# Loading the latents' norm weight first and scaling the content weights two rotations later

**Profiler page.** How to read it: one execution, slowest core, us unless ns; L and a number is a source line. 1 busy time by engine, 2 the same in 40 slices (tenths; PEclk the granted TensorE clock), 3 DMA queues, 4 the chain that set the end, 5 groups by cost and what they waited for, 6 DMA issues and landing times. The chain is left out here.

```text
span 937.9 us, 17383 instructions
## 1 busy us (share of the span) xinstructions
PE 843.3 (90%) x6404; PEld 614.1 (65%) x6404; DVE 761.3 (81%) x1068; ACT 442.5 (47%) x891; POOL 416.0 (44%) x409
## 2 busy tenths in 40 slices
PE   2687888888898888887999999999999999999987
PEld 2576777777777777655566666666666766667653
DVE  5566777877888878655999999999967889988884
ACT  3335656656666656645333333343354534444420
POOL 3657777767777777723554554445520000000000
PEclk9779999999999999999999999999999999999999
DMA  6345544444454454430072000000000000000000
GB/s 164 98 138 174 140 138 141 143 139 140 135 143 139 139 141 141 138 107 2 1 190 39 1 1 0 1 1 1 1 1 1 1 12 12 12 3 9 12 11 23
DMA packets 50990, 66.46 MB, mean 71 GB/s; under 512 B 6745, under 2 KB 39865, under 8 KB 50777
## 3 DMA queue, kind: packets, MB, share of 16 engines
q1 hardware_dynamic: 50010, 65.08, 24.8%
q10 hardware_dynamic: 896, 0.26, 0.2%
HBM read 42.12 MB, written 23.07 MB: 69 GB/s over the span
## 5 line engine op out<-in xcount | busy, mean ns | idle before, releaser
L477 POOL TENSOR_TENSOR e<-e,rden_d 128x1024 f32<-128x1024 f32 x64 | 122.6, 1916 | 119.3 <-DVE rden_d L834 119.3
L616 ACT ACTIVATE pt<-score 128x768 f32<-128x768 f32 x128 | 103.4, 808 | 114.6 <-PE score L1163 104.4
L899 DVE TENSOR_REDUCE mx<-score 128x6 f16<-128x768 f32 x128 | 122.8, 959 | 24.1 <-PE score L1179 23.3
L916 DVE TENSOR_TENSOR prod<-sums,rope 128x512 f32<-128x512 f32 x128 | 87.9, 687 | 52.1 <-PE sums L1148 50.1
L1108 PE MATMUL sums<-e,xn 128*128 128x512 f32 x256 | 121.1, 595 | 1.1 <-DVE raw L870 0.8
L599 ACT ACTIVATE e<-score 128x1024 f32<-128x1024 f32 x64 | 65.5, 1023 | 98.5 <-PE score L1093 98.5
L494 POOL TENSOR_SCALAR_AFFINE_SELECT pt<-pt 128x512 f32<-128x512 f32 x128 | 81.3, 636 | 59.0 <-ACT pt L616 59.0
L1175 PE MATMUL score<-mask,identb 128*128 128x256 bf16 x256 | 72.5, 283 | 26.2 <-DVE mx L899 22.6
L511 POOL TENSOR_TENSOR rl<-rot,rh 128x512 f16<-128x512 f32 x64 | 74.3, 1161 | 45.4 <-DMA rope_d<-rl 38.1
L1163 PE MATMUL score<-qs,ks 128*128 128x128 f16 x768 | 64.5, 220 | 26.4 <-DMA qs<-mT 25.1
L503 POOL TENSOR_TENSOR rot<-prod 128x512 f32<-128x512 f32 x64 | 81.6, 1275 | 1.7 <-DVE prod L916 1.7
(11 more groups left out here) (228 smaller groups left out, 2044.5 us busy)
## 6 DMA issues: line engine op xcount, KB each, us to landing
ks<-rope_d SPq DMA_DIRECT2D x96, 128.0 KB
qs<-rope_d SPq DMA_DIRECT2D x96, 128.0 KB
rope_d<-rh SPq DMA_DIRECT2D x64, 128.0 KB
rope_d<-rl SPq DMA_DIRECT2D x64, 128.0 KB
ks<-content_d SPq DMA_DIRECT2D x96, 32.0 KB
qs<-content_d SPq DMA_DIRECT2D x96, 32.0 KB
content_d<-ch SPq DMA_DIRECT2D x16, 128.0 KB, 4.3
content_d<-cl SPq DMA_DIRECT2D x16, 128.0 KB, 6.0
```

The source lines that it names most:

```text
L477: pool.tensor_tensor(w, w, rden_d[:, u % 2, :].unsqueeze(2) .broadcast_to([128, HALF_E, SLOTS]), ALU.mult).then_inc(scaled, 1)
L616: act.activation(pt[:, (u // 2) % 2, at:at + 2, :], score[:, 0:2, 0:384], ACT.Exp, scale=SCALE).then_inc(exp_done, 1)
L899: dve.tensor_reduce(mx[:, half, :, at:at + 3:2].rearrange("p b e -> p e b"), score[:, 2:4, 0:384].rearrange("p e (b t) -> p e b t", b=3), ...
L916: dve.tensor_tensor(prod[side][:, c % 2], proj_of(9 * b + m).rearrange("p (a t) -> p a t", a=2), rope[:, :, :], ALU.mult).then_inc(proj_re ...
```

**Old kernel.**

- median of three runs: 943.28 us
- profiled execution's own time: 939.64 us
- its span: 937.9 us
- PE busy: 843.3 us (90%)
- DVE busy: 761.3 us (81%)
- ACT busy: 442.5 us (47%)
- POOL busy: 416.0 us (44%)
- PE busy from 10 to 18 us: 0.00 us
- DVE busy from 10 to 18 us: 4.47 us

**Task.**

```python
kv_c = x @ W_kv                                   # 128 -> 32, the latents of keys and values
kv_c = kv_c * rsqrt(mean(kv_c * kv_c) + 1e-6) * g_kv   # g_kv: 32 numbers
q_c = x @ W_q                                     # 128 -> 64
k_content = heads(kv_c @ W_kdec, 8)               # 16 heads of 8
v = heads(kv_c @ W_vdec, 8)
q_content = heads(q_c @ W_qdec, 8)
k_rope = rope(heads(x @ W_krope, 32)); q_rope = rope(heads(q_c @ W_qrope, 32))
q = concat(q_content, q_rope); k = concat(k_content, k_rope)
scores = where(causal, q @ k.T * 40 ** -0.5, -inf)
out = (softmax(scores) @ v).reshape(...) @ W_o
```

**Modification.** ScalarE issues the four loads of `g_kv` before the four of W_kdec and W_vdec, and before its first two casts; they were behind both. VectorE calls `keys_content` in slot 5 of step -2, behind `queries_content`, and no longer at the end of step -3, ahead of `xTl`; `queries_content` moves from slot 3 to slot 5 of step -2. The two calls stand behind the rotation of that slot. The raw weights lie in `prod[1]`, first written in slot 6, instead of `prod[0]`, first written in slot 4. The signal `weights_ready` moves to the end of `keys_content`. Nothing is computed differently.

```diff
-        early = prod[0][:, :, :, :].rearrange("p a b t -> p (a b t)")
+        early = prod[1][:, :, :, :].rearrange("p a b t -> p (a b t)")
...
                 for i in range(4):
+                    act.dma_start(gain[32 * i:32 * i + 32, :], g_kv).then_inc(few_loaded, 16)
+                for i in range(4):
                     act.dma_start(craw[32 * i:32 * i + 32, 1:3, :], w_kcv).then_inc(few_loaded, 16)
                 act.wait_ge(first_loaded, 32)
                 act.activation(wlh[:, 0:QR], wqkv[:, 0:QR], ACT.Copy)
                 act.activation(wlh[:, QR:], wqkv[:, :], ACT.Copy).then_inc(latents_cast, 1)
-                for i in range(4):
-                    act.dma_start(gain[32 * i:32 * i + 32, :], g_kv).then_inc(few_loaded, 16)
...
                     for r in (32, 96):
-                        dve.tensor_tensor(wkcv[r:r + 32, :, :], cgain[r:r + 32, :, :],
-                                          wkcv[r:r + 32, :, :].bitcast(F32), ALU.subtract)
+                        ins = dve.tensor_tensor(wkcv[r:r + 32, :, :], cgain[r:r + 32, :, :],
+                                                wkcv[r:r + 32, :, :].bitcast(F32), ALU.subtract)
+                    ins.then_inc(weights_ready, 1)
+                    dve.wait_ge(weights_ready, 1)
...
                     for c in range(2):
-                        ins = dve.tensor_tensor(content_order(wqcl)[:, :, :, :, c],
...
-                    ins.then_inc(weights_ready, 1)
-                    dve.wait_ge(weights_ready, 1)
+                        dve.tensor_tensor(content_order(wqcl)[:, :, :, :, c],
...
-                        if s == 3 and k == -2:
+                        if s == 5 and k == -2:
                             queries_content()
+                            keys_content()
...
                                           ALU.subtract).then_inc(latents_ready, 1)
-                        keys_content()
                 steps(step)
```

More of the change, by code:

```diff
@@ L816, in queries_content @@
                     for c in range(2):
-                        ins = dve.tensor_tensor(content_order(wqcl)[:, :, :, :, c],
-                                                content_raw[:, :, :, :, c],
-                                                content_order(wqch)[:, :, :, :, c].bitcast(F32),
-                                                ALU.subtract)
-                    ins.then_inc(weights_ready, 1)
-                    dve.wait_ge(weights_ready, 1)
+                        dve.tensor_tensor(content_order(wqcl)[:, :, :, :, c],
+                                          content_raw[:, :, :, :, c],
+                                          content_order(wqch)[:, :, :, :, c].bitcast(F32),
+                                          ALU.subtract)
                 dve.memset(pairs(ks[0]), MINUS_ONES).then_inc(filled, 1)
```

**Forecast.** VectorE's prologue queue was taken to bound the start: the projection comes 2.6 us earlier, up to 4.8 us with short scalings; 3.7 us was taken and carried to the end, giving 939.6 us, range 936.5 to 942.8.

**Effect.** Run time went down by 0.52%.

The changed kernel took 939.03 us, the median of 12 runs (934.0 to 941.58), beside 943.17 us for the kernel before (12 runs, 940.6 to 945.15). The ratio is 0.9948, 95% interval 0.9933 to 0.9964: 0.52% of 943.17 us is 4.9 us, and the interval runs from 3.4 to 6.3 us. The profiled execution's span fell from 937.9 to 934.8 us.

What follows compares the result with a forecast made beforehand.

Steps and rivals of the forecast that it cites:

- what stood in whose way: Prologue, VectorE's queue: it waits 5.89 us for the norm's weight while TensorE idles; xTl can start 7.4 us earlier.
- the moved work: VectorE, prologue: the content-weight work, 4.35 us, is not gone and now stands in front of the third rotation.
- The sum: VectorE's operations from 15.4 us to 24.3 us; the content projection then starts at 24.4 us, 2.6 us earlier.
- the middle of the two: Gain taken as 3.7 us, between 2.6 us and up to 4.8 us if the scalings turn short.
- The cause, suspected then: VectorE's four scalings took 3.13 us while GpSimd's fills ran; behind the fills they may be short.
- 5.5 us at most: GpSimd's inverse root, at 22.03 us before, can start only after its fill ends at 16.52 us.
- the scaling had to be got out of the way: VectorE's queue, prologue: with the scaling out of the way, xTl can start near 10.4 us, 7.4 us earlier.
- the later steps would carry the lead: After the prologue: the 3.7 us gain reaches the end, each step waiting for the one before; DMA idle 20 to 27 us.
- The slower way: TensorE gets the low clock longer: 6 us more work at half speed costs 3 us, about 946 us; slower 0.06.

**Why the prediction was right, and which step of it was not.**

**The main cause.** In the prologue VectorE stood 5.89 us before the scaling of the content weights, until the norm's weight landed at 13.44 us. The scaling then met two fills on GpSimd and took 3.13 us instead of 0.78 us. Behind the whole work on these weights, in the same queue, waited the low part of the transposed input, and behind that TensorE. The change starts that low part at 9.42 us instead of 17.79, and the first content projection at 21.85 us instead of 27.04, 5.19 us earlier. The kernel became 0.52% faster (interval 0.36 to 0.67%), some 4.9 us.

**Forecast and measurement.** The forecast was 939.6 us, a gain of 3.7 us with 936.5 to 942.8 as the range; the median was 939.03 us.

**Right: what stood in whose way.** The prediction read from the trace that VectorE's queue held TensorE up, that `xTl` could follow its input at once, and that VectorE's own queue would then limit the content projection. So it came: from 13.39 us until the last rotation ends at 21.59 us VectorE has no idle stretch that the trace ascribes to a wait, and TensorE waits 3.66 us for that rotation.

**Mis-sized: the moved work.** The sum put 4.35 us for the scaling, cast and split in front of the third rotation, and so had the projection at 24.4 us, 2.6 us earlier; if the scalings became short it gave 4.8 us, without a duration for them, and took the middle of the two. They did become short: the whole took 1.99 us (16.82 to 18.81), 2.36 us less. The cause, suspected then, was shown later. With GpSimd's fills moved off that stretch of the kernel before, the same four scalings took 0.78 us, and another small operation, the `TENSOR_SCALAR` that writes `var` (two elements a row), went from 0.17 to 1.83 us where the fills now ran. The Trainium skill's page "SBUF — State Buffer", section "Who interferes with whom", states that `tensor_scalar` can run in a mode in which it and GpSimd exclude each other from a shared pair of ports, and that the later one blocks until the first is done. These traces agree: the slowed work ends where a fill ends (16.57 us for a fill's 16.52 us in the kernel before, 15.24 for 15.22 in the changed one).

**Missing from the sum: two terms.** First, four issues on ScalarE's queue (1.94 us) stood between its first casts and its normalisation. Moved ahead, they let the normalisation start at 7.28 us, where with the loads alone put back behind the casts it started at 8.23. At the projection this was worth 0.49 us. ScalarE's other casts came earlier with it: VectorE was through the latents' low part at 13.82 us and not at 15.4. Second, a new collision: `skv`, VectorE's scaling of the latents' sums of squares (two elements a row), now fell under GpSimd's last fill and took 1.39 us instead of 0.17, so the rotations behind it came 1.22 us later. That these two terms, 1.58 us one way and 1.22 us the other, nearly cancelled was luck. GpSimd's inverse root, next behind that fill, started at 15.39 us, 6.64 us earlier than before. The prediction had allowed it 5.5 us at most, because it left the fill where it was; the fill waits for a cast of ScalarE and moved ahead from 16.52 to 15.22 us at its end.

**Wrong: that the scaling had to be got out of the way.** The prediction counted the gain as what comes from moving the scaling behind `xTl`, and gave the order of the loads no term of its own. With the load order alone changed, and the scaling left in front, the projection started at 22.17 us and the kernel took 0.9962 of the time before (0.9944 to 0.9980). With the move alone it started at 22.34 us and the kernel took 0.9964 (0.9947 to 0.9981). Both together gave 21.85 us and 0.9948 (0.9933 to 0.9964). The intervals overlap, so the runs do not show that both are better than one; the start of the projection, in one trace each, is 0.32 and 0.49 us earlier with both. The load order alone cut VectorE's wait from 5.89 to 3.21 us and let the scaling run ahead of the fills, in 0.79 us instead of 3.13: 5.02 us in all. The move takes the low part of the transposed input further ahead, to 9.42 us instead of 12.77, but puts the scaling's work and the slowed `skv` between it and the projection, and of the 3.35 us between the two kernels 0.32 is left.

**The way to the end.** That the later steps would carry the lead was argued from the order of the steps. It was then tested: with the scaling done four times in the changed kernel, the projection started at 28.52 us, 6.67 us later than in the changed kernel, and the time rose from 0.9948 to 1.0023 of the kernel before, about 7.1 us. But the projection is not the last gate of the prologue. TensorE's next products wait for the copy of the projection's result (`cf`), and ScalarE makes this copy 1.3 us after it starts a cast (`rh`) for which it waits on GpSimd, in the kernel before and in all that were run. GpSimd's sum that feeds the cast comes right behind its root of `var`, the statistics that VectorE makes ahead of its third rotation. `var` starts at 24.56 us before and at 19.65 after, 4.91 us earlier, and so does the copy. So VectorE's queue is the gate, as forecast, but TensorE's next products hang on it by way of GpSimd and ScalarE, and not by the start of the projection. The leads over the kernel before, each from one trace, beside the gain in time from all runs (us, 95% interval; minus is later or slower):

| kernel | at the projection | at the copy, sequence 0 | at the copy, sequence 15 | gain in time |
|---|---|---|---|---|
| the change | 5.19 | 4.91 | 5.24 | 4.9 (3.4 to 6.3) |
| load order alone | 4.87 | 5.01 | 0.15 | 3.6 (1.9 to 5.3) |
| move alone | 4.70 | 4.41 | 4.19 | 3.4 (1.8 to 5.0) |
| fills moved, in the kernel before | 2.34 | 1.41 | 2.25 | 0.6 (-0.9 to 2.1) |
| scaling four times, in the changed kernel | -1.48 | -1.76 | -2.82 | -2.2 (-3.8 to -0.6) |

The lead at the copy of sequence 0 lies inside the interval of the gain in all five; the lead at the projection lies outside it where the fills were moved. What stays open is what the lead does in the pipeline behind the prologue: in the two profiled executions of the kernel before and the changed kernel it wanders from 3.4 to 6.1 us, and in that of the load order alone it is gone by the last sequence. That is of the size in which runs of one kernel differ, 7.6 us from the fastest to the slowest of 12 for the changed kernel, so a single trace does not show how much of a lead arrives.

**The slower way.** The prediction's counter-case was a longer stretch at the low clock, up to 946 us. The views by windows of the two kernels show it moved and not lengthened. Their columns: the stretch, its length, busy time and instructions of PE, PEld, DVE, ACT and POOL, then PE's granted clock, the DMA share and GB/s. Of the kernel before:

```profile
23.00:28.00 5.00, 2.59 (x14) 2.09 (x13) 3.38 (x10) 2.03 (x6) 2.45 (x3) 1.00 0.00 0
28.00:34.00 6.00, 5.04 (x22) 4.75 (x23) 2.31 (x4) 2.29 (x5) 5.24 (x5) 0.50 0.37 105
```

Of the changed kernel:

```profile
18.00:23.00 5.00, 1.17 (x5) 0.71 (x3) 3.66 (x11) 1.14 (x3) 2.37 (x3) 0.54 0.00 0
23.00:28.00 5.00, 4.21 (x18) 3.92 (x18) 1.51 (x3) 2.38 (x5) 4.25 (x5) 0.50 0.28 76
28.00:34.00 6.00, 4.53 (x33) 4.12 (x34) 4.19 (x12) 2.22 (x9) 4.34 (x4) 0.94 0.61 175
```

TensorE had 0.50, the lower of its two levels (1.2 GHz), from 28 to 34 us before, and from 23 to 28 us after. Over all windows of this view from 18 to 70 us, what the clock lacks to 1.00, times the length, sums to 11.9 us before and 12.0 us after; the mean over the span was 0.984 and 0.983. In the changed kernel the low level begins earlier against the work, and takes in the content projection: its first product is 0.55 us long, and 0.36 us in the kernel before. The three products of the projection take 0.97 us instead of 0.60, and between the two kernels these windows show no more than tenths of a microsecond of cost and not three.

**What to carry to other kernels.**

A wait at the head of an in-order queue has two cures, bringing the data earlier or moving the work that needs it later; price each alone before adding them up, since here an earlier start of the projection by 4.87 and 4.70 us alone made 5.19 together. And look for what releases the work behind the operation that you brought forward: with the fills moved the projection came 2.34 us earlier and the copy of its result only 1.41. Small `TENSOR_SCALAR` operations at long durations beside a GpSimd fill are a sign of waiting, not of work, so their cost must not be carried to the place to which they are moved. Small loads that an engine issues from its own queue delay that engine's next instruction: place them where it waits anyway.

**What the runs showed of the hardware.**

- GpSimd's fills of 32 x 2048 float32 (1.80 us each) hold up VectorE's `TENSOR_SCALAR`, even one of two elements a row: 0.17 us alone, 1.39 us (`skv`, changed kernel), 1.46 us (`skv`, move alone) and 1.83 us (`var`, fills moved) under a fill. `TENSOR_TENSOR` was not held up: with a PSUM input (`latents`) it took 0.43 us in the same stretch, and with both inputs in SBUF (`low`, 128x1024) it took 1.21 us wholly beside the fills, with the load order alone, and 1.22 us without a fill, in the kernel before.
- Four loads of 0.1 KB each, issued behind the large weight loads, took 5.6 us to land (median), the last at 13.44 us. Issued first they took 2.9 us. The four loads of 32 KB that were then second took 5.6 us instead of 3.4. How much of this is the order on ScalarE's queue, and how much the weight loads that SyncE had in flight by then, the runs do not separate.
